# A fused adaLN block with routed experts: the third norm's rows move from GpSimd to ScalarE, row sends and weight loads are placed anew

**Trace summary.** The page is one execution under the profiler, slowest core; times in us unless marked ns, Lnnn a source line. Parts: engine busy times, 40 slices in busy tenths (PEclk is TensorE's granted clock), DMA queues, the critical chain, the costliest instruction groups (busy, mean ns, idle before and its releaser), DMA issues.

```text
span 445.6 us, 8296 instructions
## 1 busy us (share of the span) xinstructions
PE 348.9 (78%) x2372; PEld 321.5 (72%) x2372; DVE 273.0 (61%) x742; ACT 196.2 (44%) x436; POOL 221.3 (50%) x284
## 2 busy tenths in 40 slices
PE   4898999887898869937438979788697887899480
PEld 2687998887898759735338969787596877888370
DVE  1969897988867763459493534352444435327887
ACT  2546757664474353534332444353534434432210
POOL 1666854458888885747400445445354544640000
PEclk9969999998899998968955998989989989899795
DMA  7174110001112169812241444545454443239912
GB/s 247 49 251 140 51 26 12 13 15 57 64 68 93 68 196 340 283 66 107 94 101 28 122 142 137 149 126 149 115 142 138 144 143 108 84 96 380 404 64 71
DMA packets 54731, 56.64 MB, mean 127 GB/s; under 512 B 17440, under 2 KB 47008, under 8 KB 54688
## 3 DMA queue, kind: packets, MB, share of 16 engines
q1 hardware_dynamic: 46688, 34.34, 26.4%
q0 software_dynamic: 6912, 19.93, 12.0%
q10 hardware_dynamic: 1088, 1.84, 1.2%
HBM read 31.56 MB, written 24.53 MB: 126 GB/s over the span
## 4 chain that ended last, share of the span: by engine, by line
PE 37%; DVE 23%; POOL 15%; issue 11%; another core or an unknown queue 5%; ACT 5%; DMA 3%; POOLq 0%; DVEq 0%; ACTq 0%; SPq 0%
PE ps L1500 10%; PE ps L1502 9%; PE ps L1501 9%; POOL xg_rows L605 7%; PE ps L1824 3%; DVE w_lo_routed L1218 2%; POOL hrow L590 2%; DVE y_in L1277 2%; ACT xT_hi L869 2%; POOL y_rows L634 2%; DVE gT_lo L1442 2%; POOL rstd L564 1%; DVE xT_lo L1435 1%; PE ps L1854 1%
## 5 line engine op out<-in xcount | busy, mean ns | idle before, releaser
L634 POOL DMA_INDIRECT y_rows<-y_sb,aside x80 | 76.8, 960 | 102.2 <-DVE r_g L1455 47.9
L605 POOL DMA_INDIRECT xg_rows<-hrow,slot_u x64 | 66.6, 1040 | 23.2 <-issue 18.1
L1500 PE MATMUL ps<-rpool 128*128 128x256 f32 (+3 forms) x228 | 71.4, 313 | 3.4 <-DVE rpool L1023 2.2
L1501 PE MATMUL ps<-rpool 128*128 128x256 f32 (+3 forms) x228 | 68.0, 298 | 0.0
L1502 PE MATMUL ps<-rpool 128*128 128x256 f32 (+3 forms) x228 | 67.9, 298 | 0.0
L1500 PE MATMUL ps<-w_hi_routed,xT_hi 128*128 x160 | 49.3, 308 | 4.2 <-DVE xT_lo L1435 4.0
L1500 PEld LDWEIGHTS ps<-rpool 128*128 128x128 f32 x228 | 46.3, 203 | 5.3 <-DVE rpool L1023 3.4
L1502 PE MATMUL ps<-w_hi_routed,xT_lo 128*128 x160 | 48.5, 303 | 0.0
L1501 PE MATMUL ps<-w_lo_routed,xT_hi 128*128 x160 | 48.5, 303 | 0.0
L1501 PEld LDWEIGHTS ps<-rpool 128*128 128x128 f32 x228 | 46.1, 202 | 0.5
L1502 PEld LDWEIGHTS ps<-rpool 128*128 128x128 f32 x228 | 45.8, 201 | 0.6
(11 more groups left out here) (217 smaller groups left out, 985.4 us busy)
## 6 DMA issues: line engine op xcount, KB each, us to landing
xs<-xg_rows SPq DMA_DIRECT2D x80, 128.0 KB
y_in<-y_rows SPq DMA_DIRECT2D x8, 1024.0 KB, 12.9
w_raw_routed<-in_L_ffn_we_dram SPq DMA_DIRECT2D x4, 768.0 KB
xg_rows<-empty SPq DMA_DIRECT2D x1, 2304.0 KB, 8.2
x_in<-in_L_attn_x_dram SPq DMA_DIRECT2D x16, 128.0 KB, 2.2
out_dram<-x SPq DMA_DIRECT2D x16, 128.0 KB, 1.8
wmod_sb<-in_L_wmod_dram ACTq DMA_DIRECT2D x3, 512.0 KB, 7.4
w_raw_routed<-in_L_ffn_we_dram SPq DMA_DIRECT2D x1, 1536.0 KB
```

The costliest lines, as they stand in the source:

```text
L605: nc.gpsimd.indirect_dma_start(out=xg, out_offset=bass.IndirectOffsetOnAxis(ap=slot_u[:, t, k:k + 1].bitcast(U32), axis=0), in_=hrow[:, t, ...
L634: nc.gpsimd.indirect_dma_start(out=yb, out_offset=bass.IndirectOffsetOnAxis(ap=dest[:, 2 * n + i:2 * n + i + 1].bitcast(U32), axis=0), in_ ...
L1500: nc.tensor.matmul(dst, w[0], x_[0], start=first, stop=False)
L1501: nc.tensor.matmul(dst, w[0], x_[1], start=False, stop=False)
```

**Starting point.**

- median of three runs: 444.06 us (441.83 to 448.56)
- profiled execution: 447.44 us, span 445.6 us
- TensorE busy, share of the span: 348.9 us, 78%
- VectorE: 273.0 us, 61%
- GpSimd: 221.3 us, 50%
- ScalarE: 196.2 us, 44%
- DMA: 56.64 MB, 127 GB/s
- chain of waits that ended last, largest shares: TensorE 37%, VectorE 23%, GpSimd 15%, issue 11%
- of GpSimd in it: row sends, third norm's rows: 7% and 2% of the span

**Task.**

```python
mod = (_silu(c) @ wmod).reshape(2, 6, 1, -1)            # sa, ca, ga, sb, cb, gb
h = _layernorm(x) * (1 + ca) + sa                       # norm 1
x = x + ga * attention(h)                               # norm 2 inside, causal, residual of h
h = _layernorm(x) * (1 + cb) + sb                       # norm 3
probs = softmax(h @ w_router)
top_w, top_i = top_k(probs, 4); top_w /= sum(top_w)
g = silu(h @ we1[e]) * (h @ we3[e]) * cw[:, e]          # each of 16 experts, 256 -> 128
moe_out = sum over e of g @ we2[e]
shared = silu(h @ ws1) * (h @ ws3) @ ws2
x = x + gb * (shared / 5 + moe_out * 4 / 5)
```

**Change tried.** The third norm's rows are written by ScalarE as an Identity activation with scale and bias; GpSimd computes only the bias (`mean_shift` now serves norms 2 and 3). The sends of rows inside the loop are given out differently: 2, 3, 2, 4, 6, 6, 4, 6 in steps 9 to 16 in place of 4, 4, 4, 4, 5, 5, 6, 3; the rest follows the loop. The routed weights are loaded in four pieces in place of two, the first two pieces without the wait for the last transposed probabilities; their splits follow the pieces' order and the first three are placed before the third shared unit. The sum of the second group of shared units (`shared_out(1)`) comes behind the low parts of the first pair's rows on VectorE.

```diff
--- before.py
+++ after.py
@@ -64,7 +64,8 @@
 
 
 
-LATE = 12
+LOADS = ((0, 4), (7, 12), (4, 7), (12, 16))
+LOADED = [(n, e) for n, (first, end) in enumerate(LOADS) for e in range(first, end)]
 
 
 TAIL = 3
@@ -109,7 +110,7 @@
 NG = TILES // BT
 
 
-SENDS = {9: 4, 10: 4, 11: 4, 12: 4, 13: 5, 14: 5, 15: 6, 16: 3}
+SENDS = {9: 2, 10: 3, 11: 2, 12: 4, 13: 6, 14: 6, 15: 4, 16: 6}
 
 
 RANKED_AT = (7, 10, 14)
@@ -344,7 +345,7 @@
         s_ld_c, s_ld_cols, s_ld_qkv, s_ld_o, s_ld_wr = (sem(n) for n in (
             "ld_c", "ld_cols", "ld_qkv", "ld_o", "ld_wr"))
         s_ld_wmod = [sem(f"ld_wmod{n}") for n in range(3)]
-        s_ld_s, s_ld_w = sem("ld_w_shared"), [sem(f"ld_w{n}") for n in range(2)]
+        s_ld_s, s_ld_w = sem("ld_w_shared"), [sem(f"ld_w{n}") for n in range(len(LOADS))]
         s_x = [sem(f"x_loaded{n}") for n in range(4)]
         s_out = sem("out_stored")
 
@@ -364,7 +365,7 @@
         tl = {n: sem("t_" + n) for n in (
             "bn1", "stat1", "u", "h", "bn2", "stat2", "xlo", "negmax", "vqlo", "ptlo", "rinv", "x1", "bn3", "stat3",
             "hlo",
-            "shift2", "rmul", "resid", "z2", "h2row", "lg",
+            "shift2", "shift3", "rmul", "resid", "z2", "h2row", "lg",
             "xT", "vq", "scores", "pT", "h2T", "pv",
             "xn", "xf", "xhi", "exp", "vqhi", "pthi", "h2f", "hhi")}
 
@@ -465,11 +466,13 @@
             done(sp, "resid", TILES - 1)
             done(sp, "xT", TILES - 1)
             done(sp, "xlo", TILES - 1)
-            done(sp, "pT", B * UNITS - 1)
             sp.wait_ge(s_gb, 1)
-            load_routed(sp, 0, LATE, s_ld_w[0])
-            done(sp, "pv", TILES - 1)
-            load_routed(sp, LATE, E, s_ld_w[1])
+            for n, (first, end) in enumerate(LOADS):
+                if n == 2:
+                    done(sp, "pT", B * UNITS - 1)
+                if n == 3:
+                    done(sp, "pv", TILES - 1)
+                load_routed(sp, first, end, s_ld_w[n])
 
             sp.wait_ge(s_places, 3)
             place = [nc.alloc_register(SP_ENGINE, f"place{n}") for n in range(4)]
@@ -563,12 +566,13 @@
                     done(pool, READ_BY[n], t - 4)
                 nc.gpsimd.tensor_tensor(r, v, minus_half[:].broadcast_to(wide), ALU.pow).then_inc(s_rstd, 1)
 
-            def mean_shift(t):
-
-                j = place_of(2, t)
-                inverted(pool, 2, t)
-                nc.gpsimd.tensor_scalar(shift[:, 1, t % 4:t % 4 + 1], mv[:, 1, j, 0:1], rstd[:, 1, j:j + 1], -1.0,
-                                        ALU.mult, ALU.mult).then_inc(tl["shift2"], 1)
+            def mean_shift(n, t):
+
+                j = place_of(n, t)
+                inverted(pool, n, t)
+                nc.gpsimd.tensor_scalar(shift[:, n - 1, t % 4:t % 4 + 1], mv[:, n - 1, j, 0:1],
+                                        rstd[:, n - 1, j:j + 1], -1.0, ALU.mult, ALU.mult
+                                        ).then_inc(tl[f"shift{n}"], 1)
 
             def residual(t):
 
@@ -580,15 +584,6 @@
                 done(pool, "rmul", t)
                 nc.gpsimd.tensor_tensor(x1[:, t, :], x1[:, t, :], x_in[:, t % 4, :], ALU.add
                                         ).then_inc(tl["resid"], 1)
-
-            def norm2(t):
-
-                j = place_of(3, t)
-                inverted(pool, 3, t)
-                if t == TILES - 1:
-                    pool.wait_ge(s_regions, 32)
-                nc.gpsimd.tensor_scalar(hrow[:, t, 0:D], x1[:, t, :], mv[:, 2, j, 0:1], rstd[:, 2, j:j + 1],
-                                        ALU.subtract, ALU.mult).then_inc(tl["z2"], 1)
 
             sent = [0]
 
@@ -612,11 +607,9 @@
                     residual(s + 3)
                 for group in norms_of(s):
                     inverse_std(group)
-                    for n, t in group:
-                        if n == 2:
-                            mean_shift(t)
-                        if n == 3:
-                            norm2(t)
+                    for n, t in reversed(group):
+                        if n > 1:
+                            mean_shift(n, t)
                 if 0 <= s and s + 3 < TILES:
                     residual(s + 3)
                 if s == 3:
@@ -704,12 +697,10 @@
                 act.wait_ge(s_wvo_lo, B)
                 nc.scalar.activation(w_hi_s[:, e, :], w_raw_s[:, e, :], ACT.Copy).then_inc(s_whi_s, 1)
 
-            def split_routed(e):
-
-                if e == 0:
-                    act.wait_ge(s_ld_w[0], 5 * 16)
-                if e == LATE:
-                    act.wait_ge(s_ld_w[1], 5 * 16)
+            def split_routed(k):
+
+                n, e = LOADED[k]
+                act.wait_ge(s_ld_w[n], 5 * 16)
                 done(act, "pv", TILES - 1)
                 nc.scalar.activation(w_hi_r[:, e, :], w_raw_r[:, e, :], ACT.Copy).then_inc(s_whi_r, 1)
 
@@ -734,6 +725,15 @@
             def router_exp(g):
                 act.wait_ge(s_shifted, g + 1)
                 nc.scalar.activation(cw[:], cw[:], ACT.Exp).then_inc(s_rexp, 1)
+
+            def norm2(t):
+
+                j = place_of(3, t)
+                done(act, "shift3", t)
+                if t == TILES - 1:
+                    act.wait_ge(s_regions, 32)
+                nc.scalar.activation(hrow[:, t, 0:D], x1[:, t, :], ACT.Identity, scale=rstd[:, 2, j:j + 1],
+                                     bias=shift[:, 2, t % 4:t % 4 + 1]).then_inc(tl["z2"], 1)
 
             def norm2_cols(t):
 
@@ -785,6 +785,8 @@
                     if s - 4 >= 0:
                         norm2_rows(s - 4)
                     norm2_hi(s - 3)
+                if 0 <= s - 2:
+                    norm2(s - 2)
                 t = s + 2
                 if 0 <= t < TILES:
 
@@ -845,7 +847,11 @@
             g_hi_step(1)
             norm2_rows(TILES - 3)
             norm2_hi(TILES - 2)
-            splits = {3: [0, 1], 4: [2, 3, 4], 5: [5, 6, 7, 8], 6: [9, 10, 11, 12], 7: [13, 14, 15]}
+            split_routed(0)
+            split_routed(1)
+            norm2(TILES - 1)
+            split_routed(2)
+            splits = {3: [3], 4: [4, 5, 6], 5: [7, 8, 9], 6: [10, 11, 12], 7: [13, 14, 15]}
             for n in range(2, UNITS_FIRST):
                 silu_step(n)
                 if n == 2:
@@ -858,8 +864,8 @@
                 if n == 2:
                     router_exp(NG - 1)
                     load_table(ACT.Silu)
-                for e in splits.get(n, []):
-                    split_routed(e)
+                for k in splits.get(n, []):
+                    split_routed(k)
 
             def x_hi(n):
 
@@ -1008,7 +1014,7 @@
             def stats_end(n, t, read_by):
                 done(dve, f"bn{n}", t)
                 done(dve, read_by, t - 4)
-                if t >= 4:
+                if n == 1 and t >= 4:
                     inverted(dve, n, t - 4)
                 nc.vector.bn_aggr(mv[:, n - 1, place_of(n, t), :], bn[:, n - 1, place_of(n, t), :]).then_inc(tl[f"stat{n}"], 1)
 
@@ -1212,9 +1218,10 @@
                 nc.vector.tensor_tensor(w_lo_s[:, e, :], w_raw_s[:, e, :], w_hi_s[:, e, :].bitcast(F32), ALU.subtract
                                         ).then_inc(s_wlo_s, 1)
 
-            def split_routed(e):
-
-                dve.wait_ge(s_whi_r, e + 1)
+            def split_routed(k):
+
+                _, e = LOADED[k]
+                dve.wait_ge(s_whi_r, k + 1)
                 nc.vector.tensor_tensor(w_lo_r[:, e, :], w_raw_r[:, e, :], w_hi_r[:, e, :].bitcast(F32),
                                         ALU.subtract).then_inc(s_wlo_r, 1)
 
@@ -1384,7 +1391,7 @@
                 if 0 <= s - 3 < TILES:
                     norm2_lo(s - 3)
                 if 0 <= t < TILES:
-                    stats_end(3, t, "z2")
+                    stats_end(3, t, "shift3")
                 if s == 0:
                     modulation1(1)
                 if s == 4:
@@ -1405,6 +1412,8 @@
             g_lo_step(1)
             logits(TILES - 2)
             norm2_lo(TILES - 2)
+            for k in range(3):
+                split_routed(k)
             g_step(2)
             logits(TILES - 1)
             route_choose(NG - 1)
@@ -1415,7 +1424,7 @@
             route_slots(NG - 1)
             norm2_lo(TILES - 1)
             g_lo_step(3)
-            splits = {4: [0, 1, 2], 5: [3, 4, 5], 6: [6, 7, 8, 9], 7: [10, 11, 12, 13, 14, 15]}
+            splits = {4: [3, 4, 5], 5: [6, 7], 6: [8, 9, 10], 7: [11, 12, 13, 14, 15]}
             for n in range(SH, UNITS_FIRST):
                 g_step(n)
                 g_lo_step(n)
@@ -1425,9 +1434,8 @@
                     route_places()
                 if n == 6:
                     route_tables()
-                for e in splits.get(n, []):
-                    split_routed(e)
-            shared_out(UNITS_FIRST // SH - 1)
+                for k in splits.get(n, []):
+                    split_routed(k)
 
             def x_lo_rows(n):
 
@@ -1458,6 +1466,7 @@
```

(1 more changed line is left out.)

**Predicted.** GpSimd was taken to set the pace in steps 9 to 15, with TensorE and VectorE close behind. Terms 6.5 - 1.5 + 2.5 = 7.5 us gained gave 436.5 us, range 430 to 445.

**After the run.** Slower: a run takes 2.5% more time than it did.

| | before | after |
|---|---|---|
| median | 444.4 us (441.7 to 448.6) | 458.1 us (452.1 to 462.1) |
| ratio, 95% interval | | 1.025, 1.019 to 1.031 |
| profiled execution, span | 447.4 us, 445.6 us | 454.6 us, 452.7 us |
| steps 2 to 8 of the loop | 54.8 us | 61.2 us |
| steps 9 to 15 | 68.2 us | 57.6 us |

A step is counted here from GpSimd's first instruction of it to that of the next. The kernel became slower, where 436.5 us was forecast. The ratio leaves out disturbed executions, so it is smaller than that of the two medians.

A forecast was written before the change was run, and what follows sets the result against it.

The forecast's parts named there:

- Steps 9 to 15: Loop steps 9 to 15: GpSimd sets the pace; fewer normalisations and sends there take 12.8 us off it, 6 to 7 gained.
- assumed floor of 61 us: Steps 9 to 15: TensorE and VectorE, with their waits for each other, hardly fall under 61 to 62 us.
- the added activations fit into ScalarE's idle time: In the loop: the activations added to ScalarE fit into its idle time; no cost entered in the sum.
- strongest way to the other side: ScalarE waits each step for GpSimd's bias, earlier loads slow other transfers: 1 us more in each of 14 steps, 450 us.
- VectorE follows the run of sends, so that two more cost 2.5 us: Behind the loop: two more sends lose 2.5 us if VectorE follows the burst, partly made good in step 16; 1.5 us net.
- The shared sum and the splits: Before the first routed product: the sum moves behind, five splits stay; 2.4 + 0.9 us, of which about 2.5 us count.

**Why the prediction was wrong.**

**The main cause.** The forecast was 436.5 us, faster; the changed kernel took 458.1 us, 2.5% slower (1.019 to 1.031). Behind the loop over tiles GpSimd now issues 31 indirect sends without a pause, from 173.8 to 214.3 us, and while it does, what TensorE has computed reaches the other engines late (the hold, in what follows). ScalarE waited 11.42 and then 18.26 us for products whose last matmuls stand at 184.60 and 189.51 in the trace. The first wait ended with the sends still running, the second 3.7 us after they had ended. With one pause of 5 us in the sends, and nothing else changed, the second wait was gone, the stretch from step 17 to the first routed product took 60.3 us rather than 72.8, and the ratio was 1.000 (0.995 to 1.005); so the missing pause cost about 2.5%, 11 us. With GpSimd waiting ahead of five of the sends for TensorE's progress the changed kernel was at 0.991, and the kernel before, treated in the same way, at 0.981.

**Why the change brought it about.** No part did it alone: with the third norm's rows on ScalarE and all else as before the ratio was 0.992, with the rows back on GpSimd and all else as changed 0.993. In the kernel before VectorE waited 10.0 us for the last rank during the first run of sends, so the addresses of the last 16 sends came late and GpSimd paused for 5.1 us, from 191.75 us on; the rank and the held activation came 2.1 and 2.3 us into that pause. In the changed kernel the last rank was read at 184.9 us, just ahead of the hold, the addresses were ready at 187.1, and no pause came. The sixth shared unit's activation, one of eight ahead of the routed products, was caught and with it three units of work: the first routed product came 30.4 us after the last send, where the kernel before took 18. With the rows back on GpSimd the sends had no pause either, but TensorE was one unit further when the hold began, and the product came 19.6 us after the last send.

**Steps 9 to 15: the step was right, and its size differs from trace to trace.** The prediction said that GpSimd set the pace there and that 6 to 7 us of 12.8 would be gained. The stretch fell from 68.2 to 57.6 us, 10.6 us. The assumed floor of 61 us, from TensorE's 57.8 us of work, did not hold in this trace: TensorE was busy for 50.3 us, with 402 matmuls rather than 427 between GpSimd's same two steps and a granted clock of 1.00 rather than 0.95. In two versions of the changed kernel, with waits added to the sends behind the loop and these steps left as they are, they took 63.8 and 64.1 us, with waits in the last steps whose cause these runs don't settle. So the gain was 4 to 11 us, with the forecast inside. Step 16, with six sends for three, took 11.7 us rather than 9.4.

**That the added activations fit into ScalarE's idle time: this step failed.** Idle time was not the only question; program order was the other. The normalisation stands ahead of the keys' rows and waits for GpSimd's bias. ScalarE's timeline of the changed kernel in step 3:

```profile
49.00 0.60 ACT L735 ACTIVATE hrow<-x,shift,rstd 128x256 f32<-128x256 f32 x1 [2.33 <-POOL shift L573]
```

Steps 2 to 8, where GpSimd sent nothing and had no time to give back, took 61.2 us rather than 54.8. About 3 us of that lie in one step, the seventh, which took 13.5 us in this trace at a granted clock of 0.75. With only the rows on ScalarE and all else as before, at a clock of 1.00, the stretch took 58.2 us; with the same activations at the end of each step, 56.3 us. So, by one trace of each, the move cost 3.4 us here: 1.9 us by the order and 1.5 us that stayed when the order was mended. The sum had it at nothing. The prediction had named this wait as its strongest way to the other side, and priced it at 14 us; it was the lesser loss.

**That VectorE follows the run of sends, so that two more cost 2.5 us: this step failed, and it is the one that made the forecast wrong.** It was read rightly in part: the wait of 10.04 us did end with the run. But it was put down as a delay of fixed place and size, to be lengthened by two sends, and stood in the sum with 1.5 us. That other products of TensorE can be held as well, and that the pause behind the run would be gone, was not drawn from it. The stretch from step 17 to the first routed product grew from 62.5 to 72.8 us, where a gain of 1 us was forecast.

**The shared sum and the splits: right in kind, without effect.** Five splits took 4.42 us and the sum came behind the rows' low part. VectorE even waited 1.39 us for the rows' high part, so the place was won; but everything there stood behind the held activation.

**What stays open.** The trace has the start of each matmul, and by the Trainium skill (Perfetto Trace Analysis, section on the Tensor Engine instruction) the end that a profiler reports for a matmul is estimated, not measured. So these runs can't tell a matmul that really ended late from an increment that was held. That TensorE itself was slow has some support: with the rows back on GpSimd, matmuls of one group with no wait between them came up to 2.8 us apart while the sends ran. Nor do the runs show through what the sends do it, or when a hold begins: with sends running since 173.8 us the rank's products of 183.4 us still came through in the changed kernel, and with sends running since 175.5 us those of 184.4 us did not in the kernel before. And in the changed kernel with GpSimd waiting for TensorE's progress, where only one of the waits took time, 2.67 us, the 24 sends behind it ran for 30 us without a pause and without a long hold.

**What to carry to other kernels.**

A long unbroken run of indirect DMAs from GpSimd may not be free for engines that exchange nothing with it: look for waits marked remote within the run or at its end, and try letting GpSimd wait, every few sends, for a sign of TensorE's progress. In the changed kernel one such wait of 2.67 us was enough. A wait that looks like a loss may be the pause that limits another; before it is removed, ask what will run without a break when it is gone. And an operation moved to an idle engine takes its wait along: put it where its input is old, behind what the next tile needs.

**What the runs showed of the hardware that was not expected.**

Beside sends of about 1.26 us each (0.96 us and 0.30 us of issue) from GpSimd the effects of TensorE's matmuls came late by up to some 28 us (189.51 to 217.94), with the DMA engines only 29.5% busy and no other traffic but one packet of instructions. They came late one by one, not all at the end: the recorded increments in the changed kernel are at 195.10 and 212.59 us with the sends running, and at 217.54 us, 3.3 us after the last send had ended. Where a pause of 5 us began at 195.34 us, the same last two came at 197.24 and 197.36 us. ScalarE and VectorE passed work to each other without delay meanwhile (195.49, 196.12 and 196.84 us in the changed kernel). TensorE fell idle, and its granted clock from step 17 to the first routed product was 0.75 in the changed kernel, 0.80 in the kernel before.
